# Grouping of the first four of 32 sequences in a fused embedding, attention and expert layer: one group of four or two of two

**Trace summary.** How to read it: one execution, slowest core, us unless ns; L and a number is a source line. 1 busy time by engine, 2 the same in 40 slices (tenths; PEclk the granted TensorE clock), 3 DMA queues, 4 the chain that set the end, 5 groups by cost and what they waited for, 6 DMA issues and landing times.

```text
span 2797.8 us, 42972 instructions
## 1 busy us (share of the span) xinstructions
PE 1900.5 (68%) x10458; PEld 1626.1 (58%) x10458; DVE 1627.8 (58%) x6153; ACT 665.7 (24%) x1058; POOL 1854.1 (66%) x1940
## 2 busy tenths in 40 slices
PE   4665548878777777767666777668776666665660
PEld 3444437667666666656555666557665665565560
DVE  5446665667677666677666676667664434434332
ACT  0221213333222222222222222222221112111110
POOL 6235776555777777777777777777777773777106
PEclk8777877898888787788887777787775567666665
DMA  6201127777777677767675776667677777787652
GB/s 258 113 23 35 52 86 210 205 208 202 209 207 214 197 203 204 201 176 216 196 202 167 211 210 195 188 180 211 196 226 209 224 227 201 218 226 204 184 163 59
DMA packets 632234, 511.53 MB, mean 183 GB/s; under 512 B 65329, under 2 KB 598578, under 8 KB 629426
## 3 DMA queue, kind: packets, MB, share of 16 engines
q1 hardware_dynamic: 570546, 382.84, 47.1%
q0 software_dynamic: 61440, 125.95, 15.9%
HBM read 340.76 MB, written 167.77 MB: 182 GB/s over the span
## 4 chain that ended last, share of the span: by engine, by line
POOL 40%; issue 18%; SPq 15%; PE 12%; DVE 7%; DMA 5%; DVEq 1%; ACT 1%; POOLq 0%
POOL x_dram L452 17%; POOL y_got L463 15%; POOL gath L439 8%; SPq L373 6%; SPq L374 5%; DMA x_rows<-x_dram 4%; PE ps_u L960 3%; PE ps_y L969 3%; PE ps_x L831 2%; SPq L367 2%; PE ps_a L865 1%; SPq L384 1%; DVE res L787 1%; DVE xn L647 1%; PE ps_c L875 1%
## 5 line engine op out<-in xcount | busy, mean ns | idle before, releaser
L452 POOL DMA_INDIRECT x_dram<-xn,idx x768 | 750.3, 977 | 373.8 <-issue 232.2
L463 POOL DMA_INDIRECT y_got<-y_dram,idx x768 | 729.8, 950 | 362.0 <-issue 231.5
L831 PE MATMUL ps_x<-ident,x_rows 128*128 128x128 f32 x1344 | 279.8, 345 | 617.6 <-DMA x_rows<-x_dram 361.6
L831 PEld LDWEIGHTS ps_x<-ident,x_rows 128*128 128x128 f32 x1344 | 193.1, 175 | 715.6 <-DMA x_rows<-x_dram 398.3
L960 PE MATMUL ps_u<-x_cols,w_exp 128*128 128x128 f32 x2688 | 494.2, 345 | 3.9 <-DVE hid L800 0.2
L969 PE MATMUL ps_y<-w_exp,hid 64*128 64x128 f32 x2688 | 495.3, 337 | 1.9 <-DVE hid L800 1.1
L439 POOL DMA_INDIRECT gath<-emb,ids x384 | 367.9, 958 | 192.1 <-issue 115.8
L497 ACT ACTIVATE gated<-ps_u 64x512 f32<-64x512 f32 x336 | 197.9, 589 | 1136.1 <-PE ps_u L960 1131.9
L960 PEld LDWEIGHTS ps_u<-x_cols,w_exp 128*128 128x128 f32 x2688 | 458.7, 257 | 14.3 <-issue 13.4
L969 PEld LDWEIGHTS ps_y<-w_exp,hid 64*128 64x128 f32 x2688 | 421.1, 236 | 59.6 <-issue 38.0
L800 DVE TENSOR_TENSOR hid<-gated,ps_u 64x512 f32<-64x512 f32 x336 | 232.4, 692 | 275.1 <-ACT gated L497 270.6
(11 more groups left out here) (153 smaller groups left out, 1948.6 us busy)
## 6 DMA issues: line engine op xcount, KB each, us to landing
w_exp<-experts SPq DMA_DIRECT2D x1344, 128.0 KB
x_rows<-x_dram SPq DMA_DIRECT2D x336, 256.0 KB
y_dram<-y_rows SPq DMA_DIRECT2D x336, 256.0 KB, 2.8
x_dram<-y_rows SPq DMA_DIRECT2D x2, 10240.0 KB, 45.6
x_dram<-xn,idx POOLq DMA_INDIRECT x768
y_got<-y_dram,idx POOLq DMA_INDIRECT x768
out<-res SPq DMA_DIRECT2D x32, 256.0 KB, 3.0
gath<-emb,ids POOLq DMA_INDIRECT x384
```

The source lines that it names most:

```text
L452: pool.indirect_dma_start(x_dram[g % 2], bass.IndirectOffsetOnAxis(ap=idx[:, s, c, k:k + 1], axis=0), xn2[:, s % XN_RING, c, :], None).the ...
L463: pool.indirect_dma_start(y_got[:, r % YG_RING, k, :], None, y_dram[g % 2], bass.IndirectOffsetOnAxis(ap=idx[:, s, c, k:k + 1], axis=0)).t ...
L831: last = pe.transpose(chunk(dst, c), part, ident[:, :])
```

**Timings so far.**

| what | value |
|---|---|
| time, median of 3 runs | 2784.11 us (2779.89 to 2792.88) |
| the profiled execution's own time | 2799.83 us |
| its span in the trace | 2797.8 us |
| TensorE, matmul | busy 1900.5 us (68%) |
| VectorE | 1627.8 us (58%) |
| ScalarE | 665.7 us (24%) |
| GpSimd | 1854.1 us (66%), in 1940 instructions |
| DMA | 511.53 MB, mean 183 GB/s |
| mean granted TensorE clock | 0.754 |

**Computes.**

```python
h = einsum('bsk,dk->bsd', concat([ngram_embed(x, emb_n, n) for n in (2, 3, 4)]), proj_w) + proj_b
h = h + attn(layernorm(h))          # scores * decay ** (distance - 1), strictly causal, one sequence at a time
xf = layernorm(h).reshape(-1, 128)  # 16384 tokens
top_vals, top_idx = top_k(xf @ w_gate.T, 6)
comb = zeros.at[arange(T)[:, None], top_idx].set(softmax(top_vals))
x1 = silu(einsum('td,eid->tei', xf, w1)); x3 = einsum('td,eid->tei', xf, w3)
routed = einsum('ted,te->td', einsum('tei,eid->ted', x1 * x3, w2), comb)
shared = silu(xf @ w_sg.T) * (xf @ w_su.T) @ w_sd.T
out = h + routed + shared
```

**Modification.**

```diff
-GROUPS = (4, 4, 4, 4, 4, 4, 4, 2, 2)
+GROUPS = (2, 2, 4, 4, 4, 4, 4, 4, 2, 2)
...
                 for k in range(TOP_K):
-                    pool.indirect_dma_start(y_got[:, r % YG_RING, k, :], None, y_dram[g % 2],
+                    pool.indirect_dma_start(y_got[:, r % YG_RING, k, :], None, y_dram[g % 2][0:QUADS[g] * QUAD * P, :],
                                             bass.IndirectOffsetOnAxis(ap=idx[:, s, c, k:k + 1], axis=0)
                                             ).then_inc(s_y_got[r % YG_RING], 16)
```

**Outcome.** Run time went up by 0.55%.

| | before | after |
|---|---|---|
| time, median | 2789.18 us (16 runs, 2779.61 to 2799.21) | 2802.76 us (16 runs, 2796.84 to 2813.1) |
| ratio | | 1.0055, 95% interval 1.0042 to 1.0068 |
| the profiled execution's own time, its span | 2799.83 us, 2797.8 us | 2807.34 us, 2804.5 us |
| quads | 336 | 352 |
| DMA | 511.53 MB | 528.39 MB |

The changed kernel is slower by 13.6 us, half a per cent. The spans of the two profiled executions lie only 6.7 us apart, and 6.3 us of that are there when sequence 12 is sent, the send of round 17.

The account below looks back on a forecast made before the run. From 661.85 us on, GpSimd's indirect DMA issue, one every 1.27 us, was taken to bound the kernel before. Sequence 12 sent 3 us later gave 2784 + 3 = 2787 us; forecast 2788 us, between 2772 and 2812.

Parts of the forecast that it names:

- The first send, 82 us earlier and given back: First send in round 3 at 150 us, not 232; sequences 3 and 4 sent at 299 and 480 us.
- The path up to round 17: After sequence 4's send, 180 issues without pause end at 709 us; rounds 13 to 16 bring sequence 12 at 971 us.
- The added quads: 16 more quads, in rounds 5 to 10, listed as added work with no time of their own.
- No change behind round 17: From the send of sequence 12 on nothing changes; only rounds ahead of 661.85 us leave GpSimd waiting.
- 3 us later than before: Send of sequence 12, round 17, at 971 us against 968 us; waits move but stay, so 2784 + 3 us.
- the send at 968 us: Old kernel's send of sequence 12, from its send at 661.85 us plus four rounds of 76.6 us.
- The way to slower that the prediction named: Rounds 6 to 8 take 70 us, not 62, adding 24 us: 2811 us; slower by over 0.5% had chance 0.33.

Follow-up runs that it names:

- the second comparison: The changed kernel run again unchanged, for a second trace, against the kernel before: 2800.95 us (10 runs), ratio 1.0047.

**Why the prediction was near, and its size too small.**

**The main cause.** GpSimd issues 1,920 indirect DMAs at about 1.27 us each, 612 of them before sequence 12 is sent, and for the 1350 us behind that send it issues them without a wait over a microsecond. In eight traces of five kernels the rest of the span takes 1827 to 1832 us, whether the send starts at 932 or at 974 us. The change makes the kernel slower because GpSimd waits longer ahead of that send: 184.0 and 177.6 us in two traces of the changed kernel, and 169.5 to 174.7 us in four traces of the old schedule. In all eight traces the moment of the send is these waits plus 789 to 792 us. With the 56 early quads given out seven a round instead of ten, which also moves the fetches of sequences 2 and 3 from rounds 11 and 12 to rounds 13 and 14, the waits fell to 142.4 us, the send came at 932.2 us instead of 972.9 us, and the kernel took 2763.5 us instead of 2802.8 us. That run shows that the end follows the waits; with the bound on the fetched rows alone the old kernel took 2787.1 us beside 2787.9 us, so the bound has no part in it.

**The first send, 82 us earlier and given back: right.** The prediction put the first send at 150 us; it started at 147.8 us, 85 us earlier than before. It put the sends of sequences 3 and 4 at 299 and 480 us; they started at 295.7 and 476.6 us. Of the 85 us, 54 us are waits saved (58.3 us up to the first send, where they were 112.0 us), and nearly all of the rest are 24 gathers, 30 us, that now stand behind that send instead of ahead of it. Behind it the waits grew by 63 us, from 62.6 to 125.7 us, most of it in two waits that the old order does not have, 47.3 us for the results of group 0 and 19.0 us for the places of sequence 4. Within the sum two slips cancel: the old kernel's sends of sequences 5 to 8 are 63.6 us apart, 190.8 us for three, where the prediction took 62, and it took off 5 us because two rounds compute no places, where its own 4.4 us for each are 8.8 us. So that the send of sequence 4 was met within 3 us is in part luck.

**The path up to round 17: right in its terms.** From the send of sequence 4 it counted 180 issues without a pause, ending at 709 us; they ended at 712 us, as it had overlooked a wait of 7.1 us, and began 3 us earlier. Rounds 13 to 16 were to take GpSimd to the send of sequence 12 at 971 us; it was 972.9 us in one trace and 966.7 us in another.

**The added quads: right as far as tried.** The prediction gave them no price of their own. With 16 fewer the kernel took 2804.4 us, as much as with them. Two effects cancel in that run: behind the send of sequence 4 the waits are 9 us shorter, and that send is 11 us later, for a reason that stays open.

**No change behind round 17: right.** The stretch is the same within 5 us in every trace. The prediction also had it that only the rounds ahead leave GpSimd waiting, and that was wrong. In the last rounds it waits 39.8 to 44.4 us for the places of a sequence and 121.9 to 126.4 us for the last results of quads; it does so in every trace of either kernel, so this moved nothing.

**The step that failed: "3 us later than before", the size of the sum.** By the medians the difference is 13.6 us. The term that was mis-sized is the old kernel's side of the subtraction, the send at 968 us. It was worked out as 661.85 + 4 x 76.6, although 60 issues at the pace of 889 in 1125 us are 75.9 us, and the trace it rests on has that send at 966.55 us. That trace is of an execution of 2799.8 us, slower than each of the 16 timed executions of the old kernel, whose median is 2789.2 us. Three more traces of the old schedule show 959.5, 960.2 and 963.6 us. The waits ahead of the four sends of sequences 5 to 8 sum to 62.6 us in the first and to 57.6 us in the second trace of it. The mean of the four is 962.4 us; that of the two traces of the changed kernel is 969.8 us, so traces put the loss at 7 us. The medians put it at 13 to 14 us, in two comparisons. About 5 of the remaining 6 us can be put down to the choice of executions: the four traced ones of the old schedule took 2793.7 us on average, 4 to 7 us above its medians of 2787 to 2789 us, and the two of the changed kernel took 2801.6 us, which is between its medians of 2801.0 and 2802.8 us. That the untraced executions of the old schedule send sequence 12 earlier by that much is worked out and not seen in a trace.

**The time itself and the chances.** The forecast of 2788 us was 15 us short of 2802.8 us. Some 5 us of that are its base, the 2784.1 us of three runs of the old kernel, which took 2789.2 us in 16 runs. It gave 0.57 to a change within 0.5% and 0.33 to one slower by more; the ratio of 1.0055, interval 1.0042 to 1.0068, and 1.0047 in the second comparison lie on the border of the two, so the case that it held likelier was not clearly met.

**The way to slower that the prediction named** was not met: it had rounds 6 to 8 at 70 us for fetches beside quads or a lower clock. They took 60.1 us each, and the granted clock between 295 and 476 us was 0.92 of full speed, above the 0.83 of the old kernel's quad rounds between 416 and 662 us. The stretch of the old kernel and then that of the changed one, start:end, length, busy us (instructions) of PE, PEld, DVE, ACT and POOL, granted clock, DMA share, GB/s:

```profile
416.00:662.00 246.00, 199.83 (x1199) 170.04 (x1199) 154.10 (x597) 77.73 (x123) 140.35 (x146) 0.83 0.72 204
...
295.00:476.00 181.00, 141.80 (x949) 121.89 (x948) 111.43 (x397) 59.92 (x97) 80.26 (x84) 0.92 0.73 205
```

In the changed kernel GpSimd issued 84 instructions there in 181 us, less than two thirds of its pace: this is where the waits lie.

**How a fetch or send is to be read.** The last indirect DMA of group 2's sends starts at 710.88 us and its instruction is busy for 0.97 us, while its data landed after 2.25 us, in the chain of waits of the changed kernel:

```profile
710.88 2.25 DMA x_dram<-xn,idx
713.29 2.96 DMA x_rows<-x_dram
716.29 1.12 PE ps_x L831 x4
```

The next indirect DMA starts at 712.16 us, before that data has landed: what paces GpSimd is the instruction and the 0.30 us behind it, not the data. On this chain the landing of a group's sends counts once, here at 713 us, just before its first quad is loaded. The Trainium skill, "Perfetto Trace Analysis", section "DMA Instruction — SWDGE (GPSIMD)", says that the profiler ends such an instruction when its descriptors are generated and not when the data has moved. The trace agrees: the instruction ends after 0.97 us and the data lands after 2.25 us.

**What to carry to other kernels.**

When one in-order engine paces most of what follows, the end moves only with the moment at which that engine stops waiting, so sum its waits up to there: an earlier start of its first task is worth nothing if the next barrier takes it back. Here the first send came 85 us earlier; the 54 us of waits that this saved came back as 63 us of waits later on. Work on the other engines costs little in rounds that the pacing engine fills and is dear in rounds that it leaves waiting, so spread it and the pacing engine's own work evenly: the same 56 quads at seven a round instead of ten, with two fetches moved beside later quads, made a loss of 14 us a gain of 24 us against the old kernel. And where the expected difference is a few tenths of a per cent, look where the profiled execution stands among the timed ones before subtracting from its rows.

**What the runs showed of the hardware.**

The cost of a quad depends on how many share a round: an early round takes 41 us with none, 49.8 us with seven and 60.1 us with ten. That is about 1.3 us for each of the first seven (8.8 / 7) and 3.4 us for each of the last three (10.3 / 3), at a granted clock of 0.88 with seven and 0.92 with ten. That the first ones fit into gaps of the attention's chain is a guess that no run tried. The pace of GpSimd's indirect DMAs hardly depended on the load here: one per 1.26 us (87 in 110 us) in a stretch with the DMA engines at 0.19 and one per 1.27 us (889 in 1125 us) where they are at 0.70. The four timed executions with seven quads a round lie within 0.9 us of each other, the 16 of the kernel before within 20 us; the cause is not known.
